# Cross-attention and routed experts in one kernel: context loads in one run per partition, a new order at the start, at the early map and at the end of the batches

**Profiler page.** The page is one execution under the profiler, slowest core; times in us unless marked ns, Lnnn a source line. Parts: engine busy times, 40 slices in busy tenths (PEclk is TensorE's granted clock), DMA queues, the critical chain, the costliest instruction groups (busy, mean ns, idle before and its releaser), DMA issues.

```text
span 388.8 us, 9613 instructions
## 1 busy us (share of the span) xinstructions
PE 359.6 (92%) x2062; PEld 303.1 (78%) x2063; DVE 300.9 (77%) x1087; ACT 221.2 (57%) x488; POOL 228.7 (59%) x482
## 2 busy tenths in 40 slices
PE   7799999999999999999999897796999999999980
PEld 6688888888888888888878786674887877878860
DVE  4668888898899899899989887646877767767760
ACT  3577776777777677777767664622444344444410
POOL 5154765666666666665656565736566566666731
PEclk9999999999999999999999998996999999999996
DMA  7958878878989978889866954843355444445410
GB/s 188 235 165 237 189 185 225 204 191 209 220 186 195 227 190 229 194 205 227 189 171 173 249 150 123 230 125 95 123 165 163 152 140 139 142 136 157 143 51 0
DMA packets 39442, 67.26 MB, mean 173 GB/s; under 512 B 10578, under 2 KB 11094, under 8 KB 39416
## 3 DMA queue, kind: packets, MB, share of 16 engines
q1 hardware_dynamic: 32600, 50.35, 52.1%
q0 software_dynamic: 6624, 16.58, 13.8%
q10 hardware_dynamic: 192, 0.03, 0.0%
HBM read 51.68 MB, written 17.10 MB: 177 GB/s over the span
## 4 chain that ended last, share of the span: by engine, by line
PE 54%; DMA 12%; DVE 11%; issue 7%; POOL 5%; SPq 5%; ACT 2%; POOLq 1%; DVEq 1%; ACTq 0%
PE read_both L1160 9%; DMA ctx_sb<-in_ctx 8%; PE read_both L1161 8%; PE ctx_ps L1101 8%; PE score_ps L1195 4%; PE score_ps L1197 4%; PE score_ps L1196 4%; POOL out_rows L605 4%; PE score_ps L1126 3%; PE score_ps L1123 3%; PE score_ps L1124 3%; PE score_ps L1125 3%; PE prob_ps L1110 2%; PE ctx_ps L1181 2%; DMA x_sb<-mid_rows,take 2%
## 5 line engine op out<-in xcount | busy, mean ns | idle before, releaser
L1160 PE MATMUL read_both<-ctx_sb 125*112 125x264 f32 x192 | 61.6, 403 | 0.3 <-ACT ctx_sb L685 0.3
L528 POOL DMA_INDIRECT token_list<-pay,pos x32 | 32.3, 1010 | 47.8 <-DVE pos L902 47.3
L988 DVE TENSOR_TENSOR ctxT_lo<-ctx_ps,ctxT_hi 128x375 fp32r<-128x375 f32 x96 | 49.3, 541 | 13.3 <-ACT ctxT_hi L635 13.0
L1195 PE MATMUL score_ps<-w_hi,ctxT_hi 128*128 x140 | 59.2, 423 | 0.0
L1161 PE MATMUL read_both<-ctx_sb 125*112 125x256 f32 x192 | 57.6, 382 | 0.0
L1101 PE MATMUL ctx_ps<-ident,ctx_sb 125*128 125x125 f32 x384 | 53.0, 273 | 4.2 <-DMA ctx_sb<-in_ctx 2.4
L1197 PE MATMUL score_ps<-w_lo,ctxT_hi 128*128 x140 | 56.1, 401 | 0.0
L1196 PE MATMUL score_ps<-w_hi,ctxT_lo 128*128 x140 | 56.0, 400 | 0.0
L596 POOL DMA_INDIRECT x_sb<-mid_rows,take x35 | 34.4, 982 | 30.8 <-DVE ctx_sb L942 12.0
L605 POOL DMA_INDIRECT out_rows<-ctx_sb,put x35 | 41.3, 1180 | 16.8 <-issue 9.4
L1101 PEld LDWEIGHTS ctx_ps<-ident,ctx_sb 125*128 125x128 f32 x384 | 43.1, 143 | 6.5 <-DVE ctxT_lo L988 2.4
(11 more groups left out here) (141 smaller groups left out, 818.9 us busy)
## 6 DMA issues: line engine op xcount, KB each, us to landing
ctx_sb<-in_ctx SPq DMA_DIRECT2D x32, 672.0 KB
w_raw<-in_L_ffn_W SPq DMA_DIRECT2D x32, 256.0 KB, 4.7
x_sb<-in_x SPq DMA_DIRECT2D x32, 224.0 KB, 3.5
mid_rows<-x SPq DMA_DIRECT2D x32, 224.0 KB, 2.8
ctx_sb<-in_ctx SPq DMA_DIRECT2D x32, 78.0 KB
ctx_sb<-in_L_ffn_b SPq DMA_DIRECT2D x8, 256.0 KB, 4.8
li<-token_list SPq DMA_DIRECT2D x35, 2.0 KB
x_sb<-mid_rows,take POOLq DMA_INDIRECT x35, 3.4
```

The lines of the kernel that those rows point to most:

```text
L988: dve.tensor_tensor(ctxT_lo[:, k, 0:M], ctx_ps[k % 2][:, 0:M], ctxT_hi[:, k, 0:M].bitcast(F32), ALU.subtract).then_inc(ctxT_ok, 1)
L1160: pe.matmul(read_a, turned[:, 0:S], turned[:, S:SE + HALF], start=(c == 0), stop=(c == MC - 1))
L1195: pe.matmul(y_ps[a][:, :], hi, w_hi[:, chunk], start=(k == 0), stop=False)
```

**Old kernel.**

| what | value |
|---|---|
| runs | 390.94, 391.01, 392.18 us; median 391.01 |
| the profiled execution | 390.84 us |
| its span | 388.8 us |
| TensorE busy | 359.6 us (92%) |
| DVE, ACT, GpSimd busy | 300.9, 221.2, 228.7 us |
| mean granted TensorE clock | 0.977 |
| DMA | 67.26 MB, 173 GB/s |

**Reference program.**

```python
x = x + tanh(g_xattn[0]) * xattn(layernorm(x), ctx, mask)
    # scores = x_n . ctx / sqrt(512), masked softmax over 375, times ctx; 0 where a batch has no valid row
x = x + tanh(g_ffn[0]) * ffn(layernorm(x))
    # probs = softmax(x_n @ Wg); e = argmax; (x_n @ W[e] + b[e]) * probs[e]
```

**Modification.** Five edits:

1. **Context rows.** On the host eight zeros are put ahead of each row of 512, and `ctx_sb` has rows of 8 + 512. A partition's three rows are then one run in memory and in the buffer. The turned weights go to a buffer of their own, `turned`, in two slots; ACT copies twice a batch (336 columns, then the logits' 24 into the eight places), and `prT_ok` counts both. The wait on `read_mm` becomes the one for two slots.
2. **Start.** ACT's queue issues the small array ahead of the mask. DVE's two mask operations stand behind the first statistics (`mask_rows`); `valid_sum` and `which_valid` move behind the first two batches' turns. The second row of warm-up matmuls has 6 instead of 16.
3. **Early map and lists.** `make_map` is done at step 26 (parts 1; 2 and 3; 4 and 5) instead of 27, and SyncE loads lists 0 to 3 ahead of its step 27 instead of behind it.
4. **Last four batches.** DVE's steps 31 to 33 are written out: a batch's choice follows its residual at once. On TensorE the readout of batch 31 stands ahead of the turn of rows 1, the ranks of batches 29 to 31 stand with other neighbours, and three experts' numbers are loaded at once. ACT copies batch 31's weights before it normalises rows 1. GpSimd issues tile 0's gather and scatter ahead of batch 30's filing.
5. **Late map.** The late count stands behind tile 3's products instead of tile 2's; parts 3 and 4 of the map share a tile.

```diff
-        ctx_sb = sb("ctx_sb", [P, 4 * MC, SE + D])
+        ctx_sb = sb("ctx_sb", [P, 4 * MC, E + D])
+        turned = sb("turned", [P, 2, MC * S])
...
-                sp.dma_start(ctx_sb[0:MAIN, chunks(j), SE:], rows_of[0:MAIN, :, :]).then_inc(ctx_ld[j.slot(4)], 16)
+                sp.dma_start(ctx_sb[0:MAIN, chunks(j), :], rows_of[0:MAIN, :, :]).then_inc(ctx_ld[j.slot(4)], 16)
...
-            run(sp, 0, B - 4, batch, loop_to=TAIL)
+            run(sp, 0, B - 5, batch, loop_to=TAIL)
...
             for t in range(4):
                 load_list(Count(t))
+            batch(Count(B - 5))
...
-                if at == B + 1:
-                    tile(Count(0))
-                    tile(Count(1))
+                if at in (B, B + 1):
+                    tile(Count(at - B))
...
-                if j.at_least(4):
-                    act.wait_ge(read_mm, j.times(1, -3))
-                act.activation(ctx_sb[0:MP, chunks(j), 0:SE],
-                               prob_ps[0:MP, 0:MC * SE].rearrange("p (c s) -> p c s", c=MC), ACT.Copy).then_inc(prT_ok, 1)
+                if j.at_least(2):
+                    act.wait_ge(read_mm, j.times(1, -1))
+                both = prob_ps[0:MP, 0:MC * SE].rearrange("p (c s) -> p c s", c=MC)
+                act.activation(turned[0:MP, j.slot(2), :].rearrange("p (c s) -> p c s", c=MC), both[:, :, 0:S], ACT.Copy
+                               ).then_inc(prT_ok, 1)
+                act.activation(ctx_sb[0:MP, chunks(j), 0:E], both[:, :, S:SE], ACT.Copy).then_inc(prT_ok, 1)
...
-                if at in (TAIL + 1, TAIL + 2):
-                    make_map(dve, early_step, early_map_ok, 0, at - TAIL + 1)
-                if at == TAIL + 3:
-                    make_map(dve, early_step, early_map_ok, 0, 4)
-                    make_map(dve, early_step, early_map_ok, 0, 5)
+                if at in (TAIL + 1, TAIL + 2):
+                    for part in (2, 3) if at == TAIL + 1 else (4, 5):
+                        make_map(dve, early_step, early_map_ok, 0, part)
...
-                    pe.wait_ge(prT_ok, j.times(1, 1))
+                    pe.wait_ge(prT_ok, j.times(2, 2))
...
-                make_map(dve, late_step, late_map_ok, 1, n - 1)
+                for part in ((1,), (2,), (3, 4), (5,), ())[n - 3]:
+                    make_map(dve, late_step, late_map_ok, 1, part)
...
+        if name == "ctx_2048":
+            room = inputs["L0_ffn_b"].shape[0]
+            a = _np.concatenate([_np.zeros(a.shape[:2] + (room,), a.dtype), a], axis=2)
```

More of the change, by code:

```diff
@@ L250, in build @@
         put = sb("put", [P, 4], U32)
-        rows, biases, res = x_sb, ctx_sb[:, 0:E, SE:], ctx_sb[:, E:E + 4, SE:]
+        rows, biases, res = x_sb, ctx_sb[:, 0:E, E:], ctx_sb[:, E:E + 4, E:]
         rn = sb("rn", [P, 2, D])
@@ L623, in _ @@
         def _(act):
+            act.dma_start(small_sb[:, :], small).then_inc(small_ld, 16)
             act.dma_start(mask_u8[:, :], mask).then_inc(mask_ld, 16)
[L625 removed]
             act.wait_ge(small_ld, 16)
@@ L1074, in turned_x @@
                 dve.tensor_copy(xnT_full[:, 0:S], xT_ps[:, KS * S:KC * S]).then_inc(xnT_full_ok, 1)
-            run(dve, -3, B + 2, batch_and_tiles, loop_to=TAIL)
-            for n in range(2, 2 * TURN):
+            run(dve, -3, B - 1, batch_and_tiles, loop_to=TAIL)
+            choose_now(Count(B - 3))
+            residual(Count(B - 2))
+            logits(Count(B - 2))
+            low_rows(Count(0))
+            choose_now(Count(B - 2))
+            stats2(Count(B - 2))
+            inverse(Count(B - 1))
+            aggregate2(Count(B - 2))
+            gated_inverse(Count(B - 1))
+            place(Count(B - 3))
+            residual(Count(B - 1))
+            logits(Count(B - 1))
+            low_rows(Count(1))
+            choose_now(Count(B - 1))
+            stats2(Count(B - 1))
+            aggregate2(Count(B - 1))
+            take_rows(Count(4))
+            finish(Count(0))
+            low_rows(Count(2))
+            place(Count(B - 2))
+            take_rows(Count(5))
+            finish(Count(1))
+            low_rows(Count(3))
+            place(Count(B - 1))
+            take_rows(Count(6))
+            finish(Count(2))
+            for n in range(3, 2 * TURN):
                 tile(Count(n))
-                if n == 2:
+                if n == 3:
                     read_counts(1)
@@ L1157, in read_out @@
                         pe.wait_ge(gv_ok, 1)
-                turned = ctx_sb[0:MP, MC * j.slot(4) + c, :]
-                pe.matmul(read_a, turned[:, 0:S], turned[:, S:SE + HALF], start=(c == 0), stop=(c == MC - 1))
-                last = pe.matmul(read_b, turned[:, 0:S], turned[:, SE + HALF:], start=(c == 0), stop=(c == MC - 1))
+                weight, values = turned[0:MP, a, c * S:(c + 1) * S], ctx_sb[0:MP, MC * j.slot(4) + c, :]
+                pe.matmul(read_a, weight, values[:, 0:E + HALF], start=(c == 0), stop=(c == MC - 1))
+                last = pe.matmul(read_b, weight, values[:, E + HALF:], start=(c == 0), stop=(c == MC - 1))
                 if c == MC - 1:
```

78 lines of the change are left out of this document (41 added, 37 removed).

**Effect.** Change in run time: -1.4%.

The changed kernel took 385.24 us (median of 4 runs, 384.22 to 386.46), the kernel before 390.98 beside it (4 runs, 389.50 to 392.18): a ratio of 0.9856, 95% interval 0.981 to 0.990, so it is faster, by 1.4%. Measured again later, it gave 384.99 in 6 runs beside 390.31 for before (15 runs). Some executions of every kernel ran at a lower granted clock and took over 1.5% longer than the fastest; the medians and ratios in this document leave them out, and only map_in_step was profiled in one. The forecast was 382.3 with a range of 379.3 to 387.0: right in sign and in range, with 5.7 us gained where 8.7 were forecast.

A forecast was written before the change was run, and what follows sets the result against it. TensorE, busy 92% of the span, was taken as the bound, with time lost in its waits and slow clock. Terms A to F sum to -8.5 us from the profiled 390.84, so 382.3 us, range 379.3 to 387.0.

The forecast's parts named there:

- D: From batch 25's scores to batch 31's: early map and lists a step sooner, -4.9 us.
- E: From batch 31's scores (time T) to the turn of rows 7: new order removes waits, -4.2 us, bounds -2 and -6.
- A: Start: first context load lands sooner as one long run, mask operations later; -0.9 us, bounds +0.2 and -1.6.
- Rival 1: Clock falls in the tail's new 2.1 us wait: +2.2, so 384.5 us; chance 0.20.
- B: Loop from batch 1 to 25: faster context loads remove half of the 2.4 us over clean steps, -1.2 (0 to -1.4).
- C: Every batch: readout waits for ACT's second copy too, +0.06 us each, +1.9 on 31 batches (0 to +4).
- part (2): D's next four steps: earlier map makes PE wait some 0.5 us twice, context load's 0.98 goes; 1.1 over.
- part (3): D's batch 28 step: lists issued some 7 us sooner, so the 4.26 us over a clean step goes.
- F: Late map: parts 3 and 4 share tile 5, so list and rows 12 come later; +0.8 us (0 to +1.2).
- Rival 2: Long runs no faster: A and B are 0, D's 0.98 stays; +3.1, 385.4 us; chance 0.18.
- Rival 3: Lists gain nothing: batch 29's weight piece and the earlier map cost PE what they free; +4.3, 386.6 us; chance 0.05.
- Rival 4: Slower than before: long-run context loads take longer, at 0.7 us longer 397.5 us; chance 0.05.

The follow-up runs named there:

- map_in_step: Changed kernel with the early map's parts 2 to 5 moved from ahead of the residual to ahead of the low parts: 386.78 us (8 runs).
- experiment 2: Kernel before with only the new layout, long runs and second copy, otherwise in its old order: 392.30 us for 390.99, ratio 1.003.
- Experiments 1: Changed kernel with each context load again three runs of 2,048 bytes a partition, in the new layout: 389.95 us against 385.24.
- experiment 3: Changed kernel without ACT's second copy, 383.38 us, or with the readout half that needs only the first copy going first, 383.89 us; changed kernel 385.24.
- four_moves: Changed kernel with readout halves swapped, expert register loads ahead of batch 31's scores, batch 29's weight piece ahead of the lists, and gathers issued earlier: 383.12 us.
- short_again: Changed kernel with three short runs a partition per context load, run again beside the unaltered changed kernel on one chip: 389.18 us against 384.99.
- lists_late: Changed kernel with the four lists behind the last context load and the map parts a step later, as before: 386.82 us against 385.24.
- experts_sooner: Changed kernel with PE's three register loads of expert numbers moved ahead of batch 31's scores: 383.19 us against 385.24.
- more_warm_up: Changed kernel with 20 warm-up matmuls behind the first group instead of 6: 385.07 us (5 runs).
- no_second_copy: Changed kernel without ACT's 24-column copy, so the logits' part through attention is left out: 383.38 us against 385.24.

**Why the prediction was right in sign and 3 us too large.**

The gain is 3.0 us short of the forecast: D lacks 1.3 and E 1.0, the other terms gave 0.2 more than said, and 0.9 is that the profiled execution was shorter than the median. A came out right by other shares than I had reckoned, and in E two errors of 1 us cancelled at rows 4.

**A, start: -0.9 forecast, -0.8 measured in one profile, +0.1 in the other.** The mechanism was partly right. The first turn came at 7.48 us for 8.28. By the chain of waits the load landed 6.10 us after its second issue before, 5.74 and 6.14 in the two profiles with short runs and the new order, and 5.62 and 5.87 in the changed kernel's two; that issue itself came at 2.04, 2.02, 2.01 and twice 1.73. So 0.3 of the 0.8 us is SP's queue, where a long run is issued sooner; what the load gains in flight, 0.2 to 0.5, is no more than executions of one kernel differ by, and its share for the order of the small loads is not shown. The 0.65 of transfer that I had put on "a third of the runs" is not there. What I missed is the delay of a small load beside a long run (experiment 2), and that the clock may be low for the first batches: in the second profile of the same kernel (0.79 from 6 to 14 us) it took 6.53 us from the first turn to batch 0's scores, for 5.84. Rival 1 belonged here too: "nothing, as long as the clock stays at 1.00 there" left it out.

**B, context loads in the loop: right, and a little more.** Over clean steps of its own length the loop from batch 1 to 25 was 2.3 us long before (24 steps of 7.175), and 1.0 and 0.6 after (7.235): -1.3 and -1.7, for -1.2. Experiments 1 and 2 show the same from both sides: short runs in the new layout bring back 0.6 and 0.7 us, long runs in the old kernel take the steps of 7.5 away but for the first. They do not end every wait: the first profile of after has one of 0.30 us for a context load in the loop, at 172.73, where my list of signs had none.

**C, the second copy: right in size.** Clean steps went from 7.17 to 7.235, +0.06, as worked out from the rows; 0.18 us for the small copy where 0.19 was taken. The end of the readout's wait is this copy (experiment 3). The price by the Trainium skill, "ScalarE: Activation LUTs", section "What ACT_TABLE_LOAD costs" (an estimate of 0.09 us from its figures), was the worse one here: the step grew by 0.065.

**D, map and lists: -4.9 forecast (with C's six steps -4.5), -3.2 and -3.7 measured.** The step to batch 26 came out 0.1 shorter than said (8.64 us for 7.17 + 1.6), and the `take` wait and the fallen clock are gone. Two steps of the reasoning failed. In part (2) I let the context load's 0.98 go; it is still there, as 1.21 us in the first profile: the load starts 2.0 us sooner than before (211.19 for 213.15) but takes 8.22 us for 6.17, so it lands no sooner. In the second profile 0.78 of `hot` stands in its place. So about 1 us is lost there either way, and map_in_step shows that ahead of the low parts the map has no free place either. And the step of batch 31 is 0.6 to 0.7 long, for which I took 0, bound +1. ACT did not wait for the weight piece; PE waits 0.43 us for a low part on DVE, behind an operation that is long beside GpSimd's split of that piece (timeline, DVE and POOL, then PE):

```profile
236.02 1.23 DVE L897 TENSOR_TENSOR acc<-acc,hot 112x8 bf16<-112x8 bf16 x1
...
235.95 1.28 POOL L479 TENSOR_TENSOR w_lo<-w_raw,w_hi 128x512 fp32r<-128x512 f32 x1
...
239.01 0.41 PE L1157 MATMUL score_ps<-ctxT_hi,xnT_hi 128*120 128x384 f32 x1 [0.43 <-DVE ctxT_lo L987]
```

The small `acc` operation takes 0.15 us at the median of its 32 times and 1.23 here, until GpSimd's split ends. That this makes the step long is read, not tested: in four_moves `acc` took 0.16 and the step was long by its loads, and in short_again it took 0.54, a load wait of 0.53 stood beside it, and the step was 7.89 as well. Besides, part (3) counted the 4.26 us as the lists' doing whole: by lists_late the move is worth 2.4 to 2.9. The step of 11.43 us before held a slow clock (0.86 in the window from 230 to 242) that the 10.88 of lists_late, with a longer wait, did not.

**E, the tail: -4.2 forecast, -3.2 and -2.8 measured.** The chain is the one described. Readout 31 starts at T+6.3 where I had T+5.3: the three register loads cost more than I gave them, and stand beyond residual 30, which was done at 246.5 (a wait of 1.78 us on "issue"):

```profile
247.63 0.67 PE L1194 MATMUL read_both<-ctx_sb,turned 125*112 125x264 f32 x2 [1.78 <-issue]
...
250.32 0.60 PE L1215 MATMUL ctx_ps<-ident,rn 128*128 128x128 f32 x4
...
259.09 0.66 PE L1215 MATMUL ctx_ps<-ident,rn 128*128 128x128 f32 x4 [2.03 <-ACT rn L645]
...
267.87 0.66 PE L1215 MATMUL ctx_ps<-ident,rn 128*128 128x128 f32 x4 [1.42 <-ACT rn L645]
```

The Trainium skill, "DMA: Bandwidth & Descriptors", section "Latency and other measured facts", gives such a load a floor of about 600 ns; by that three of them are an estimated 1.8 us, and the trace agrees with 1.78 and 1.80 (2.1 to 2.4 in other runs).

So residual 31 ends at T+10.1 for T+9.2 (the 1.1 us to the list's issue were counted from its end), and list 4 and the finish of tile 0 are each 1 us late too: the finish ends at T+16.9 for T+15.9. Yet rows 4 turn at T+21.6, as forecast. That is luck. I had counted a gather as 1.0 us of issue and 3.5 more to land, but the 3.5 of the earlier trace rows begin with the issue (take of list 4, finish 0's second part, gather 4, `rn` of rows 4):

```profile
255.54 0.15 DVE L913 CAST take<-li 128x1 uint32<-128x1 f32 x1 [1.31 <-DMA li<-token_list]
257.44 0.75 DVE L947 SCALAR_TENSOR_TENSOR ctx_sb<-score_ps,li,x_sb 128x512 f32<-128x512 f32 x1
```
```profile
258.48 1.02 POOL L597 DMA_INDIRECT x_sb<-mid_rows,take  x1 [2.97 <-DVE ctx_sb L947]
```
```profile
262.02 0.81 ACT L645 ACTIVATE rn<-x_sb,li 128x512 f32<-128x512 f32 x1 [1.64 <-DMA x_sb<-mid_rows,take]
```

What was mis-sized is thus the readout's wait (T+6.3 for T+5.3) and, against it, the gather; and two waits were not in the sum. PE waits 2.03 us before rows 3, whose gather is issued behind residual 31 and a filing and lands 5.8 us after its start; that costs nothing in the end, since in the second profile it landed 1.1 us sooner and rows 4 turned at T+21.6 all the same. And rows 5 wait 1.42 us for their gather, which stands on GpSimd behind a scatter and a filing, so that rows 7 come at T+33.7 for T+32.7. The waits I forecast (1, 2 and 1 us before products 2, rows 4 and rows 6) are 2.03, 0.29, 1.42 and 0.42 before rows 3, 4, 5 and 6. With the register loads out of the way (experts_sooner) residual 31 starts at T+8.4, rows 4 turn at T+20.2 and rows 7 at T+31.7, a microsecond ahead of the forecast.

**F, late map: right.** +0.6 and +0.2 for +0.8; PE waits 0.90 us before rows 12 at 292.80 (0.68 before), where I had said 1 to 1.5.

**The rivals.** Rival 1, the clock: in the tail it didn't fall in the profiles of after behind waits of 1.78, 1.80 and 2.03 us, but did in more_warm_up behind 1.78 and in short_again behind 2.31; so it is real, in some executions, and sits at the readout and at the start rather than at rows 4. Rival 2 (long runs no faster) gave nearly the measured time, 385.4, and was wrong as a cause: with short runs the changed kernel is 4 to 5 us slower, though only 1.2 of that shows as loads. Rival 3 (the lists gain nothing) is answered by lists_late: their move is worth 2.4 to 2.9 us, where the sum had 4.26. Rival 4 did not occur: in the second profile PE waits for no context load after the first. By the Trainium skill, "DMA: Bandwidth & Descriptors", sections "How a descriptor splits into AXI transactions" and "Why small descriptors are slow (HBM only)", a load would have been an estimated 5% longer; the rows of the loop show nothing of it, and the start shows the load no longer than with short runs (5.62 and 5.87 us for 5.74 and 6.14).

**What to carry to other kernels.**

Count what an engine's sequencer does alone (three register loads, 1.8 to 2.4 us here) as work on the path when its array is about to wait, and put it ahead of a stretch of queued work. A copy that is split in two needn't cost a wait if the product that needs only the first half goes first. And where a stall and a slow clock stand together in one profile, count only the stall as the edit's, until a second profile or a run with the stall put back shows the clock again.

**What the runs showed of the chip.**

- **The clock after a wait is not decided by the wait's length alone.** It stayed at 1.00 behind PE waits of 2.71 us (lists_late) and 3.15 us (no_second_copy), and fell behind 1.78 us (more_warm_up) and, at the start, behind 1.15 us and 0.45 us (experts_sooner). no_second_copy, timeline and window, then more_warm_up's window:

```profile
259.07 0.50 PE L1228 MATMUL score_ps<-w_hi,ctxT_hi 128*128 x1 [3.15 <-DVE ctxT_lo L927]
```
```profile
260.00:270.00 10.00, 8.47 (x43) 6.59 (x42) 8.68 (x27) 2.82 (x4) 7.86 (x8) 1.00 0.49 137
```
```profile
242.00:250.00 8.00, 6.10 (x25) 4.78 (x25) 6.58 (x29) 3.88 (x12) 5.40 (x9) 0.84 0.85 259
```

- **Long runs slow a small load beside them if it is second on its queue**: 3.1 us later for the small array (one profile each), at least 0.8 us for the mask (experiment 2).
- **A small DVE operation can last as long as GpSimd's work beside it**: 1.23 us for 0.15. The rows show that they end together, and not what they share. The kernel before had it too (1.33 us at 239.00, in the step with the slow clock), and my forecast had no term for it.
